# The batch loops of two attention stages written out on four engines

## The chip, the cores and the metric

The kernel runs on one NeuronCore of one Trainium2 chip. The metric is device time in microseconds (us) for one launch; before the change the median of three runs is 2386.48 us (2385.92 to 2396.76).

The engines are named as the profile names them: PE (TensorE, with PEld for its weight loads), DVE (VectorE), ACT (ScalarE), POOL (GpSimd) and SP (SyncE). A "q" behind a name (PEldq, DVEq) means the engine's sequencer: the part that reads the instructions, computes register values and takes branches.

## The reference

The input x is (32, 256, 128) in float32: 32 batches of 256 tokens. Four residual blocks follow one another, each on the layer-normalised x:

```
x = x + attn_a(layernorm(x))   # 16 heads of 8, causal; scores from a per-head mix matrix, with biases
x = x + ffn(layernorm(x))      # mixture of 8 experts, top 2, D=128, F=512, exact gelu, gated
x = x + attn_b(layernorm(x))   # 16 heads of 8, causal inside a window of 128 tokens
x = x + ffn(layernorm(x))      # the same experts and router
```

## The kernel before, in words

x stays in the on-chip memory as 64 tiles of 128 tokens (two per batch). The four blocks run as the stages "a", "f", "b", "g". Each engine has one program of its own that goes through the stages in order; the engines meet at semaphores only, and the order of the work on each of them is written out by hand. There is no planner.

An attention stage is a software pipeline over the 32 batches. On each of PE, DVE, ACT and POOL a function `step(b, ...)` holds everything that the engine does in one step; the parts of one step belong to different batches. In step b, PE takes the scores of batch b (four calls of `pair_round`, L1403 on: masks by L1386, L1395 and L1399, then the products L1431 to L1443, which write the scores of batch b and, for the row maxima, those of batches b+1 and b+2), the probabilities times V of batches b and b-1 (`pv_round`, L1464 and L1467), the projections of batches b+3 and b+1 and the output projection of batch b-2. DVE takes the row maxima (`row_max`, L1011 and L1013), splits the projections of batch b+3 into two parts (`split_qk`, L1021 and L1023, near the end of the step) and does the routing of the expert stage that follows (variance, ranking, slots, the rows for the experts) for batches b-2 to b-5. ACT takes the exponentials (L672) and copies out of PSUM. POOL adds the attention's output to x (L561) and scatters the rows to the experts' buffers (L548, from step 5 on). SP's part is a loop with the small transfers of the maxima (L445); the change does not touch it.

`step` is called for b = -4 to 36, and parts whose batch is outside 0 to 31 are left out of it (`live`). The calls are made in three pieces. Steps -4 to 7 are written out: their batch number is a constant in the program. Steps 8 to 27 are a hardware loop of five iterations, each with four written-out steps in its body (SPAN = 4, the depth of some rings of buffers); there the batch number lies in a register, and semaphore values and addresses are worked out from it by register instructions. Steps 28 to 36 are written out again. PE's is:

```
for b in range(-SPAN, 2 * SPAN):
    free = step(b, b % SPAN, free)
with pe.Fori(2, NB // SPAN - 1) as i:
    for k in range(SPAN):
        free = step(SPAN * i + k, k, free)
for b in range(NB - SPAN, NB + 5):
    free = step(b, b % SPAN, free)
```

with the loop at L1556, and the same on DVE (loop at L1192), ACT (L780) and POOL (L580). The loop's branch back is therefore taken four times in each attention stage and falls through once.

The expert stages "f" and "g" have loops of their own, over 72 tiles of 256 slots (four tiles in a body) and over groups of token tiles; they are not changed.

Of the kernel before, what the change touches and what calls it, by code (L numbers as in the profile page):

```python
# [47 lines left out]
SPAN = 4  # L48
# [133 lines left out]
def build(nc, ins, out, stages=("a", "f", "b", "g")):  # L182
    with ExitStack() as ctx:
        m = Model(nc, ctx, ins, out)
        sb, sem = m.sb, m.sem
        NB, NT = m.batches, m.tiles
# [6 lines left out]
        def live(b):  # L193

            return type(b) is not int or 0 <= b < NB

        def later(b):

            return type(b) is not int or b > 0
# [306 lines left out]
        @block.gpsimd  # L506
        def _(pool):
            n = 0

            def step(ins_):  # L510
                nonlocal n
                n += 1
                ins_.then_inc(s_setup, 1)
                pool.wait_ge(s_setup, n)


            step(pool.memset(v[:], 0.0))
            for par in range(2):
                step(pool.memset(v[:, par, :, :, V_ONE:V_ONE + 1], 1.0))
            step(pool.memset(causal[:], 0.0))  # L520
            step(pool.memset(window[:], 0.0))

            step(pool.affine_select(out=causal[:], in_=causal[:], pattern=[[-1, P]], compare_op=ALU.is_ge,
                                    fill=NEG, base=0, channel_multiplier=1))
            step(pool.affine_select(out=window[:, 1, :], in_=window[:, 1, :], pattern=[[-1, P]],
                                    compare_op=ALU.is_ge, fill=NEG, base=0, channel_multiplier=1))

            step(pool.affine_select(out=window[:, 0, :], in_=window[:, 0, :], pattern=[[1, P]],
                                    compare_op=ALU.is_gt, fill=NEG, base=0, channel_multiplier=-1))

            step(pool.memset(window_kq[:], 0.0))
            step(pool.affine_select(out=window_kq[:, 0, :], in_=window_kq[:, 0, :], pattern=[[1, P]],
                                    compare_op=ALU.is_ge, fill=NEG, base=0, channel_multiplier=-1))
            step(pool.affine_select(out=window_kq[:, 1, :], in_=window_kq[:, 1, :], pattern=[[-1, P]],
                                    compare_op=ALU.is_gt, fill=NEG, base=0, channel_multiplier=1))

            def attention(t):
                a, e = atts[t], follows.get(t)
                if e:
                    pool.sem_inc(e.rows_free, 2)  # L540

                def scatter(r, i, par, j):

                    if j == 0:
                        pool.wait_ge(e.staged, r + 1)
                        pool.sem_inc(e.turns, 1)
                    for c in range(TOP):
                        pool.indirect_dma_start(  # L548
                            out=x_by_slot, in_=rows[:, par, j, c, :], in_offset=None,
                            out_offset=bass.IndirectOffsetOnAxis(ap=slot_now[:, par, c, j:j + 1], axis=0),  # L550
                        ).then_inc(e.scattered[par], 16)
                    if j == QT - 1 and later(r):
                        pool.wait_ge(e.scattered[1 - par], 16 * TOP * QT * (i + par))
                        pool.sem_inc(e.rows_free, 1)

                def add_to_x(b):

                    pool.wait_ge(a.y, b + 1)
                    pool.sem_inc(s_turns, 1)
                    pair = bass.ds(2 * b, QT)  # L560
                    pool.tensor_tensor(x[:, pair, :], x[:, pair, :], y_att[:], ALU.add).then_inc(a.x, 1)  # L561

                def root(r):

                    pool.wait_ge(e.var, VAR_STEPS * r + VAR_STEPS - 1)
                    pool.tensor_tensor(root_now[:], var[:], minus_half[:], ALU.pow).then_inc(e.var, 1)

                def step(b, i, k):

                    if live(b - 2):  # L570
                        add_to_x(b - 2)
                        if e:
                            root(b - 2)
                    if e and live(b - 5):
                        for j in range(QT):
                            scatter(b - 5, i, (k - 5) % 2, j)

                for b in range(-SPAN, 2 * SPAN):
                    step(b, (b - 5) // 2, b % SPAN)
                with pool.Fori(2, NB // SPAN - 1) as i:  # L580
                    for k in range(SPAN):
                        step(SPAN * i + k, 2 * i + (k - 5) // 2, k)
                for b in range(NB - SPAN, NB + 5):
                    step(b, (b - 5) // 2, b % SPAN)

            def moe(t):
                e = moes[t]

                def store(i, par):
                    pool.wait_ge(e.y, i + 1 + RING)  # L590
                    pool.tensor_tensor(y[:, par], y[:, par], y_prob[:, par].unsqueeze(2).to_broadcast([P, ST, D]),  # L591
                                       ALU.mult).then_inc(e.scaled, 1)
                    pool.wait_ge(e.scaled, i + 1)
                    pool.sem_inc(e.turns, 1)
                    for s_ in range(ST):
                        pool.indirect_dma_start(  # L596
                            out=y_by_token, in_=y[:, par, s_, :], in_offset=None,
                            out_offset=bass.IndirectOffsetOnAxis(ap=y_row[:, par, s_:s_ + 1], axis=0),
                        ).then_inc(e.stored[par], 16)
                with pool.Fori(0, SLOT_TILES // RING) as m_:  # L600
                    for par in range(RING):
                        store(RING * m_ + par, par)

                def combine(i, ring):

                    pool.wait_ge(e.fetched[ring], 16 * TOP * (i + 1))
                    pool.tensor_tensor(y_in[:, ring, 0], y_in[:, ring, 0], y_in[:, ring, 1], ALU.add
                                       ).then_inc(e.scaled, 1)
                with pool.Fori(0, NT // CHUNK // CHUNKS) as i:
                    for ring in range(CHUNKS):  # L610
                        combine(i, ring)

            for t in stages:
                (attention if t in atts else moe)(t)
# [3 lines left out]
        def _(act):  # L618
# [40 lines left out]
            def attention(t):  # L659
# [115 lines left out]
                    if e and live(b - 2):  # L775
                        copy_xrT(b - 2)

                for b in range(-SPAN, 2 * SPAN):
                    step(b, b % SPAN)
                with act.Fori(2, NB // SPAN - 1) as i:  # L780
                    for k in range(SPAN):
                        step(SPAN * i + k, k)
                for b in range(NB - SPAN, NB + 5):
                    step(b, b % SPAN)

            for t in stages:
# [4 lines left out]
        def _(dve):  # L791
# [170 lines left out]
            def attention(t):  # L962
# [224 lines left out]
                    if e and live(b - 4):  # L1187
                        place(b - 4)

                for b in range(-SPAN, 2 * SPAN):  # L1190
                    step(b, b % SPAN)
                with dve.Fori(2, NB // SPAN - 1) as i:  # L1192
                    for k in range(SPAN):
                        step(SPAN * i + k, k)
                for b in range(NB - SPAN, NB + 5):
                    step(b, b % SPAN)
                dve.wait_ge(a.x, NB)
                dve.drain().then_inc(done(t), 1)
# [7 lines left out]
        def _(pe):  # L1206
# [59 lines left out]
            def attention(t):  # L1266
# [284 lines left out]
                    return free  # L1551

                free = None
                for b in range(-SPAN, 2 * SPAN):
                    free = step(b, b % SPAN, free)
                with pe.Fori(2, NB // SPAN - 1) as i:  # L1556
                    for k in range(SPAN):
                        free = step(SPAN * i + k, k, free)
                for b in range(NB - SPAN, NB + 5):
                    free = step(b, b % SPAN, free)  # L1560

            for t in stages:
# [59 lines left out]
```

## Time and profile before

| what | value |
|---|---|
| median of the runs | 2386.48 us (2385.92 to 2396.76, three runs) |
| the profiled execution | 2384.33 us |
| its span, first to last instruction | 2382.2 us |
| instructions | 56644 |
| PE busy | 1916.3 us (80%) |
| DVE busy | 1650.1 us (69%) |
| ACT busy | 1169.9 us (49%) |
| POOL busy | 826.1 us (35%) |
| mean granted TensorE clock | 0.902 of full speed |

The profile is of one execution. A slice is a fortieth of the span, 59.6 us. "issue" in the chain of waits is time in which an engine waited for nothing that the profile shows. The DMA queues called "instruction" bring the engines' own programs.

### The profile page before, as it was taken

What the parts mean: (1) busy time and instruction counts of PE and PEld (TensorE: products, weight loads), DVE (VectorE), ACT (ScalarE), POOL (GpSimd) and SP (SyncE); (2) the same over time, 40 slices, a digit from 0 to 9 for tenths busy, and PEclk for the clock granted to TensorE, in tenths of its full rate; (3) what the DMA queues carried; (4) which work ended last, traced back from release to release, by engine and by line L of the source; (5) the groups of instructions that cost most, each with busy time, mean ns of one, the idle gap of its engine ahead of it and who ended that gap; (6) DMA issues with size and microseconds to landing.
All of it is one profiled execution on the core that took longest, in us unless ns stands there. A gap on an engine that the chain in (4) does not pass through costs nothing.

```text
span 2382.2 us, 56644 instructions
## 1 busy us (share of the span) xinstructions
PE 1916.3 (80%) x18888; PEld 1429.7 (60%) x18888; DVE 1650.1 (69%) x4757; ACT 1169.9 (49%) x2094; POOL 826.1 (35%) x863
## 2 busy tenths in 40 slices
PE   2888887888886599999458888888888838999990
PEld 1455545545554599999424545444444428999990
DVE  4468867766776677777654677777767766777772
ACT  1456545544553366666215555455545525666660
POOL 0002212212224466666500022222222254666664
PEclk9699979878898799999758999999999968999995
DMA  3000000000000577666610000000000016776667
GB/s 99 3 3 17 17 12 18 17 12 17 12 17 22 176 227 231 232 231 227 181 31 2 3 17 17 16 11 15 16 11 15 17 50 220 228 235 230 225 211 218
DMA packets 127735, 211.96 MB, mean 89 GB/s; under 512 B 16456, under 2 KB 97994, under 8 KB 127178
## 3 DMA queue, kind: packets, MB, share of 16 engines
q1 hardware_dynamic: 109898, 172.74, 22.8%
q0 software_dynamic: 17408, 35.95, 4.4%
q8 instruction: 96, 1.57, 0.3%
q10 hardware_dynamic: 256, 1.07, 0.2%
q14 instruction: 77, 0.63, 0.1%
HBM read 167.49 MB, written 42.24 MB: 88 GB/s over the span
## 4 chain that ended last, share of the span: by engine, by line
PE 37%; issue 24%; POOL 15%; DVE 14%; ACT 6%; DMA 2%; DVEq 1%; POOLq 0%; SPq 0%; ACTq 0%
POOL y_by_token L596 10%; PE ps_scores L1395 6%; DVE negmax L1011 5%; PE ps_scores L1386 4%; PE ps_o L1464 4%; PE ps_scores L1431 4%; POOL probs L591 4%; PE ps_scores L1439 3%; DVE negmax L1013 3%; PE ps_scores L1399 3%; ACT probs L672 2%; PE ps_work L1347 2%; PE ps_o L1467 2%; PE ps_scores L1487 2%; PE ps_work L1325 1%
## 5 line engine op out<-in xcount | busy, mean ns | idle before, releaser
L1011 DVE TENSOR_REDUCE negmax<-ps_scores 128x4 f32<-128x512 f32 x256 | 177.1, 692 | 348.2 <-PE ps_scores L1439 332.4
L596 POOL DMA_INDIRECT y_by_token<-probs,y_row x288 | 339.7, 1180 | 164.8 <-POOL probs L591 117.3
L672 ACT ACTIVATE probs<-ps_scores 128x1536 f32<-128x1536 f32 x256 | 372.0, 1453 | 25.9 <-PE ps_scores L1443 25.8
L636 ACT ACTIVATE gelu<-ps_scores,w 128x256 f32<-128x256 f32 x576 | 242.0, 471 | 244.4 <-PE ps_scores L1232 243.2
L895 DVE SCALAR_TENSOR_TENSOR probs<-ps_scores,w,gelu 128x256 f32<-128x256 f32 x576 | 252.3, 479 | 153.2 <-ACT gelu L636 153.2
L1230 PE MATMUL ps_scores<-moe_hi 128*128 128x256 f32 x1152 | 351.0, 305 | 4.0 <-DVE moe_lo L918 4.0
L548 POOL DMA_INDIRECT x_by_slot<-rows,slot_now x256 | 257.7, 1007 | 273.5 <-DVE rows L1148 209.8
L1232 PE MATMUL ps_scores<-moe_hi,moe_lo 128*128 128x256 f32 x1152 | 326.6, 283 | 0.0
L1231 PE MATMUL ps_scores<-moe_lo,moe_hi 128*128 128x256 f32 x1152 | 326.4, 283 | 0.0
L1013 DVE TENSOR_REDUCE negmax<-ps_scores 128x4 f32<-128x1024 f32 x256 | 311.0, 1215 | 0.0
L1241 PE MATMUL ps_scores<-w,probs 128*128 128x128 f32 x2304 | 304.3, 275 | 2.0 <-DVE probs L895 2.0
L561 POOL TENSOR_TENSOR x<-x,y_att 128x256 f32 (+1 forms) x64 | 46.9, 733 | 710.9 <-ACT y_att L727 710.8
L1241 PEld LDWEIGHTS ps_scores<-w,probs 128*128 128x128 f32 x2304 | 282.8, 192 | 2.4 <-DVE probs L895 2.4
L1230 PEld LDWEIGHTS ps_scores<-moe_hi 128*128 128x128 f32 x1152 | 220.9, 192 | 4.8 <-DVE moe_lo L918 4.8
L1431 PEld LDWEIGHTS ps_scores<-qk_stack 24*128 24x128 f32 x1024 | 149.3, 201 | 124.1 <-issue 124.1
L1231 PEld LDWEIGHTS ps_scores<-moe_lo,moe_hi 128*128 128x128 f32 x1152 | 221.6, 192 | 0.0
L1232 PEld LDWEIGHTS ps_scores<-moe_hi,moe_lo 128*128 128x128 f32 x1152 | 220.5, 191 | 0.0
L1431 PE MATMUL ps_scores<-qk_stack 24*128 24x256 f32 x1024 | 204.2, 321 | 0.0
L1435 PE MATMUL ps_scores<-qk_stack 26*128 26x256 f32 x1024 | 199.8, 315 | 2.1 <-issue 2.1
L913 DVE TENSOR_TENSOR moe_lo<-w,moe_hi 128x1024 fp32r<-128x1024 f32 x144 | 176.5, 1226 | 31.2 <-ACT moe_hi L625 22.9
L1439 PE MATMUL ps_scores<-qk_stack 24*128 24x128 f32 x1024 | 184.6, 302 | 0.0
L1443 PE MATMUL ps_scores<-qk_stack 26*128 26x128 f32 x1024 | 180.1, 296 | 0.0
(213 smaller groups left out, 4501.1 us busy)
## 6 DMA issues: line engine op xcount, KB each, us to landing
w<-in_experts SPq DMA_DIRECT2D x144, 836.0 KB, 4.4
x_slots<-x_by_slot SPq DMA_DIRECT2D x144, 130.0 KB, 4.4
w<-y_by_token SPq DMA_DIRECT2D x64, 256.0 KB, 3.9
y_by_token<-probs,y_row POOLq DMA_INDIRECT x288, 3.2
qk_stack<-negmaxT SPq DMA_DIRECT2D x256, 8.0 KB
x_by_slot<-rows,slot_now POOLq DMA_INDIRECT x256, 2.4
out<-x SPq DMA_DIRECT2D x4, 1024.0 KB, 9.7
x_by_slot<-in_no_rows ACTq DMA_DIRECT2D x8, 130.0 KB, 3.5
```

The source lines that it names most:

```text
L548: pool.indirect_dma_start(out=x_by_slot, in_=rows[:, par, j, c, :], in_offset=None, out_offset=bass.IndirectOffsetOnAxis(ap=slot_now[:, pa ...
L596: pool.indirect_dma_start(out=y_by_token, in_=y[:, par, s_, :], in_offset=None, out_offset=bass.IndirectOffsetOnAxis(ap=y_row[:, par, s_:s ...
L672: nc.scalar.activation(probs[:, u % 2, :], scores, ACT.Exp).then_inc(a.exp, 1)
L895: last = nc.vector.scalar_tensor_tensor(hid[:, par % 2, c, :], ps_up(c), w[:, par, B_UP + c:B_UP + c + 1], gelu[:, c, :], ALU.add, ALU.mult)
L1011: nc.vector.tensor_reduce(negmax[:, 0, u ^ 1, :], ps[:, 0, :].rearrange("p (j k) -> p j k", j=G), AX.X, ALU.max, negate=True).then_inc(a.m ...
L1013: nc.vector.tensor_reduce(negmax[:, 1, u, :], ps[:, 1:3, :].rearrange("p a (j k) -> p (a j) k", j=2), AX.X, ALU.max, negate=True).then_inc ...
L1230: mm(out_c, w_hi[:, par % 2, cols], hi, start=True, stop=False)
L1231: mm(out_c, w_hi[:, par % 2, cols], lo, start=False, stop=False)
L1232: last = mm(out_c, w_lo[:, par % 2, cols], hi, start=False, stop=True)
L1241: last = mm(ps_y[par % 2][:, s_, :], hid[:, par % 2, c, s_ * P:(s_ + 1) * P], w[:, par, W_DOWN + c * D:W_DOWN + (c + 1) * D], start=(c == ...
L1431: to_max = mm(maxima[:, wide[0], wide[1]], q_stack[at, kn, j, P:S], k_stack[at, kn, j, :], start=False, stop=True, skip_group_check=True)
L1439: to_max = mm(maxima[:, 0, near], q_stack[at, kn, j, 0:P], k_stack[at, kn, j, 0:P], start=False, stop=True, skip_group_check=True)
```

## The change

In each of the four engines' attention functions the three pieces become one Python loop over all steps, so that steps 8 to 27 are written out with constants as well. The function `step`, its order and its waits stay as they are; SP's program and both expert stages stay as they are.

```diff
@@ gpsimd
-                for b in range(-SPAN, 2 * SPAN):
-                    step(b, (b - 5) // 2, b % SPAN)
-                with pool.Fori(2, NB // SPAN - 1) as i:
-                    for k in range(SPAN):
-                        step(SPAN * i + k, 2 * i + (k - 5) // 2, k)
-                for b in range(NB - SPAN, NB + 5):
+                for b in range(-SPAN, NB + 5):
                     step(b, (b - 5) // 2, b % SPAN)
@@ scalar
-                for b in range(-SPAN, 2 * SPAN):
-                    step(b, b % SPAN)
-                with act.Fori(2, NB // SPAN - 1) as i:
-                    for k in range(SPAN):
-                        step(SPAN * i + k, k)
-                for b in range(NB - SPAN, NB + 5):
+                for b in range(-SPAN, NB + 5):
                     step(b, b % SPAN)
@@ vector
-                for b in range(-SPAN, 2 * SPAN):
-                    step(b, b % SPAN)
-                with dve.Fori(2, NB // SPAN - 1) as i:
-                    for k in range(SPAN):
-                        step(SPAN * i + k, k)
-                for b in range(NB - SPAN, NB + 5):
+                for b in range(-SPAN, NB + 5):
                     step(b, b % SPAN)
@@ tensor
                 free = None
-                for b in range(-SPAN, 2 * SPAN):
-                    free = step(b, b % SPAN, free)
-                with pe.Fori(2, NB // SPAN - 1) as i:
-                    for k in range(SPAN):
-                        free = step(SPAN * i + k, k, free)
-                for b in range(NB - SPAN, NB + 5):
+                for b in range(-SPAN, NB + 5):
                     free = step(b, b % SPAN, free)
```

## Rows read from the trace of the kernel before

**Rows 1.** The page, TensorE's clock in 40 slices (9 is full speed).
```profile
PEclk9699979878898799999758999999999968999995
```

**Rows 2.** The page, chain that ended last, shares of the span by engine.
```profile
PE 37%; issue 24%; POOL 15%; DVE 14%; ACT 6%; DMA 2%; DVEq 1%; POOLq 0%; SPq 0%; ACTq 0%
```

**Rows 3.** Line L1021, once a step, in four stretches: count, ns min/median/max, first and last start.
```profile
L1021 DVE CAST qk_hi<-qk x4: 415/458/499, 176.8 to 233.8; 128x512 fp32r<-128x512 f32 x4
...
L1021 DVE CAST qk_hi<-qk x21: 415/417/499, 233.8 to 678.7; 128x512 fp32r<-128x512 f32 x21
...
L1021 DVE CAST qk_hi<-qk x4: 416/416/417, 1355.0 to 1416.5; 128x512 fp32r<-128x512 f32 x4
...
L1021 DVE CAST qk_hi<-qk x21: 415/417/419, 1416.5 to 1850.9; 128x512 fp32r<-128x512 f32 x21
```

**Rows 4.** Line L1021, the four steps of stage a that follow a branch back.
```profile
L1021 DVE CAST qk_hi<-qk x2: 415/416/417, 316.9 to 348.1; 128x512 fp32r<-128x512 f32 x2
...
L1021 DVE CAST qk_hi<-qk x2: 417/420/422, 405.7 to 434.6; 128x512 fp32r<-128x512 f32 x2
...
L1021 DVE CAST qk_hi<-qk x2: 416/416/417, 497.9 to 526.8; 128x512 fp32r<-128x512 f32 x2
...
L1021 DVE CAST qk_hi<-qk x2: 417/418/418, 590.1 to 621.1; 128x512 fp32r<-128x512 f32 x2
```

**Rows 5.** Line L1556, TensorE's branch, stage a and then stage b.
```profile
L1556 PEldq COMPARE_BRANCH  x5: 83/3652/3800, 316.0 to 677.9; - x5
...
L1556 PEldq COMPARE_BRANCH  x5: 76/208/211, 1498.6 to 1850.1; - x5
```

**Rows 6.** The chain in order of time, stage a: start, us, what.
```profile
316.79 3.07 issue
```

**Rows 7.** Stretches: us, busy (count) by engine, granted clock, DMA share, GB/s.
```profile
153.00:286.00 133.00, 111.33 (x1404) 71.70 (x1397) 107.68 (x331) 78.09 (x131) 31.50 (x34) 1.00 0.04 14
...
409.00:426.00 17.00, 15.07 (x109) 8.50 (x111) 8.51 (x28) 6.58 (x9) 1.13 (x2) 0.51 0.01 2
...
1286.00:1416.00 130.00, 113.03 (x1267) 65.71 (x1270) 88.94 (x250) 70.83 (x118) 19.41 (x23) 1.00 0.03 9
```

**Rows 8.** Line L1464, TensorE, stretch 344 to 404 and then 409 to 426.
```profile
L1464 PE MATMUL ps_o<-probs,v x96: 379/391/404, 347.1 to 400.9; 128*32 128x256 f32 x96
...
L1464 PE MATMUL ps_o<-probs,v x16: 634/634/635, 414.9 to 422.9; 128*32 128x256 f32 x16
```

**Rows 9.** Line L1021, three pairs of slow steps without a branch, first and last.
```profile
L1021 DVE CAST qk_hi<-qk x3: 415/416/419, 272.7 to 316.9; 128x512 fp32r<-128x512 f32 x3
...
L1021 DVE CAST qk_hi<-qk x3: 416/417/418, 545.9 to 590.1; 128x512 fp32r<-128x512 f32 x3
```

**Rows 10.** Line L1021, the four steps of stage b that follow a branch back.
```profile
L1021 DVE CAST qk_hi<-qk x2: 416/416/417, 1499.5 to 1524.2; 128x512 fp32r<-128x512 f32 x2
...
L1021 DVE CAST qk_hi<-qk x2: 417/418/418, 1586.4 to 1612.2; 128x512 fp32r<-128x512 f32 x2
...
L1021 DVE CAST qk_hi<-qk x2: 416/417/418, 1674.4 to 1700.5; 128x512 fp32r<-128x512 f32 x2
...
L1021 DVE CAST qk_hi<-qk x2: 418/418/419, 1762.6 to 1788.8; 128x512 fp32r<-128x512 f32 x2
```

**Rows 11.** Line L1192, VectorE's branch, and the chain behind it, stage b.
```profile
L1192 DVEq COMPARE_BRANCH  x5: 55/62/63, 1501.3 to 1852.8; - x5
...
1501.39 2.73 issue
```

**Rows 12.** DMA queues in stretches 233:679, 1286:1416, 1498:1850: packets, MB, share.
```profile
q8 instruction: 43, 0.70, 0.7%
...
q8 instruction: 11, 0.18, 0.6%
...
q14 instruction: 20, 0.16, 0.2%
```

**Rows 13.** A stretch as in rows 7, one loop iteration of stage b.
```profile
1498.00:1585.00 87.00, 72.58 (x802) 42.14 (x802) 63.72 (x201) 45.27 (x78) 22.17 (x24) 0.98 0.04 14
```

## The prediction

> **What bounds the kernel now.** I read the page's slices first. TensorE's granted clock is at full speed in most of the second attention stage (b) and in the expert stages, and below it in nearly every slice of the first attention stage (a) [rows 1]. The chain of waits puts 24% of the span down to "issue", time in which an engine waited for nothing that the profile shows [rows 2]. Both point at how the programs are fed rather than at the arithmetic.
>
> Next the pace of the steps. L1021 on VectorE runs once per step, so the distances between its starts are step times. In stage a the last three written-out steps with all routing work in them take (233.8 - 176.8) / 3 = 19.0 us each; the 20 steps of the loop take 678.7 - 233.8 = 444.9 us, 22.2 each [rows 3]. In stage b it is (1416.5 - 1355.0) / 3 = 20.5 us, and (1850.9 - 1416.5) = 434.4 us for 20, 21.7 each [rows 3]. Written out and looped steps do the same work, so the trace already holds a sample of the changed program.
>
> Where the loop loses it in stage a: the four steps behind a branch back take 31.2, 28.9, 28.9 and 31.0 us, 120.0 together [rows 4]. TensorE's branch itself takes 3.65 us in the median, up to 3.80 [rows 5], and stands on the chain as 3.07 us of issue [rows 6]. Behind it the granted clock is 0.51 for a stretch of 17 us, where the 133 us before the first fall had 1.00 [rows 7]; these are the levels of 1.2 and 2.4 GHz. The same matmul at L1464 takes 634 ns there against 391 ns [rows 8]. So a stall of under 4 us costs some 10. In three of the five iterations there is also a pair of slow steps ahead of the branch, 316.9 - 272.7 = 44.2 us for two, and the same in the last [rows 9]; no branch is near when it begins, only a fall of the clock. The other 10 steps share 444.9 - 120.0 - 3 x 44.2 = 192.3 us, 19.2 each.
>
> In stage b TensorE's branch takes 0.21 us [rows 5]. The steps behind it still take 24.7, 25.8, 26.1 and 26.2 us, 102.8 together [rows 10], since VectorE, whose branch lasts 0.06 us, then stands 2.73 us in issue, and that is on the chain [rows 11]. The other 16 steps share 331.6 us, 20.7 each.
>
> What the stall is: the queue that brings 16 KB pieces of program moved 43 of them during stage a's loop and 11 in 130 written-out us of stage b [rows 12]. In the 352 us of stage b's loop the queue view has no row for it at all; only the other instruction queue has one, with 20 packets [rows 12]. TensorE's body stays resident in stage b and is brought again on each round in stage a; VectorE's is brought again in both. A straight run of code was brought ahead of need: the first 130 us of stage b ran so at clock 1.00 and 20.5 us per step [rows 3, 7].
>
> The Trainium skill (Runtime: NRT & Kernel Launch, Instruction fetch mechanics) says that a taken branch to code outside a window of two pages forces a fetch before execution goes on, and that crossing a block in straight code is mostly hidden. One iteration of stage b issues 1,604 matmuls and weight loads [rows 13], far more than two such pages by that page's figure of 256 instructions each, and yet TensorE's branch misses nothing there [rows 5, 12]. By the rule TensorE would gain four more stalls in stage b; by the row it gains none, and the sum follows the row.
>
> **The change part by part.** Removed are four taken branches on each of four engines in each of two stages, with the refetches behind them, and the register instructions of 40 steps. Added is straight code to be brought once. Nothing is moved past any queue; SP's transfers (L445) and POOL's scatters (L548) are issued in the same order, somewhat sooner.
>
> Stage a, branches: 120.0 - 4 x 19.0 = 44.0 us. The stalls of TensorE and VectorE lie over each other there, so they are taken together, as the whole excess of those steps. Bounds: the bare stall, 4 x 3.07 = 12.3 us, if the clock fell in any case, and 44.0 us if all of it hangs on the stall. The two levels of L1464 and the 17 us behind the stall make the second the nearer; I take 44.0.
>
> Stage a, the other steps of the loop: 10 x (19.2 - 19.0) = 2.3 us from register work gone. Bounds 0 and 4; taken 2.3.
>
> Stage a, the three pairs of slow steps: excess 3 x (44.2 - 38.0) = 18.6 us. Between all of it gone, if the register work and the state left by the branch bring on the fall, and twice as much of it, if longer undisturbed running only gives more occasions. The first of these falls comes 133 us into an undisturbed stretch [rows 7, 9], the others sooner after a branch. A fall in nearly every 130 us would be three over the 20 steps. I leave it as it is: 0.
>
> Stage b, branches: 102.8 - 4 x 20.5 = 20.8 us, bounds 4 x 2.73 = 10.9 and 20.8; the steps there show directly what the stall costs, so 20.8. The other steps: 331.6 - 16 x 20.5 = 3.6 us; bounds 0 and 3.6; taken 3.6.
>
> Fetching in stage b is new for TensorE: at 11 pieces in 130 us [rows 12] some 35 for the 20 steps. From below 0: hidden behind some 12 us of matmuls each. From above a stall like stage a's, 3.65 us each, 128 us. Taken 0, since the written-out steps of the same stage, with the same fetches, are the 20.5 us. VectorE's, ACT's and POOL's code is sparser; their cover is the same measured pace. ACT's and POOL's own branches I cost at nothing: with TensorE's and VectorE's stalls gone the whole-step times above hold what they add. What is late next is the ordinary step, TensorE and VectorE in turn, 19.0 and 20.5 us.
>
> Sum: 44.0 + 2.3 + 20.8 + 3.6 = 70.7 us. From the profiled execution's span, 2382.2, that is 2311.5, and from its time, 2384.33, it is 2313.6. The median of the runs shown is 2.2 us above the profiled one, within what runs of this kernel differ by, so I forecast 2314.
>
> **The rivals.**
>
> The falls of the clock go too. For it: the 133 us of stage a [rows 7] and the 130 us of stage b hold none. Against: the first fall of the loop had no branch before it. Another 18.6 us: 2295.
>
> The falls come more often once no branch interrupts. For it: stage a's clock is low in early written-out slices too [rows 1]. Four more, at 6.2 us each, add 24.8: 2338.
>
> The Trainium skill (TensorE: Matmul & The Clock Gate, Loop structure matters more than you think) says that it is the gaps between matmuls, set by the loop nest, that decide whether TensorE stays warm; the trace agrees for the 3 us stall, and shows no gap of that kind before the other three falls.
>
> The other side: the new fetches of TensorE in stage b are not hidden. Place: each of some 35 pieces. Price up to 3.65 us. From 70.7 / 35 = 2.0 us each it takes the whole gain; at full price the kernel takes 2314 + 128 = 2442 us. Against it stand the written-out steps. Part of each fetch would lie behind other work, so I give this rival 2.5 us a piece, 2400.
>
> The change doesn't do what it says: the stall belongs to a buffer's wrap after some 1,600 instructions, not to the branch, and comes back in straight code. Then only register work goes, 6 us: 2380. Against it: the written-out 12 steps before each loop are longer than an iteration, and their last steps are at full pace.
>
> **How the numbers follow.** Forecast (falls about as before) 58%, falls gone 20%, more falls 14%, fetches not hidden 4%, stall stays 4%. The forecast's own range is 2303 to 2328, from half a stall more in stage b to fewer falls. The range to hold 8 in 10 takes in the second and the third: 2290 to 2342. 0.5% is 12 us, about what a measurement of this kernel can tell from no change. Faster by more than that: the first three and a little of the rest, 93%. Within it: 3%. Slower: 4%.
>
> **What would show it.** Right: L1021 at 19.0 us in stage a and 20.5 in stage b with no step of 25 us or more in steps 8 to 27; no branch of 3.6 us on TensorE; no stretch of 2.7 us of issue on VectorE; the 16 KB queue at work all through stage b; 20 steps of stage a in some 399 us and of stage b in 410. The falls are counted in the granted clock. Wrong: clean steps slower than 19.0 and 20.5, gaps spaced as the pieces of code are, or low clock behind no stall in more than a few places.

## The result, and the profile after

The changed kernel takes 2303.75 us (median of four runs, 2300.96 to 2314.31) against 2389.05 us for the kernel before (four runs); the ratio is 0.965, with a 95% interval of 0.9624 to 0.9676. The forecast was 2314 us, between 2290 and 2342.

The profiled execution of the changed kernel took 2314.31 us with a span of 2312.5, 69.7 us less than the span of before. It is the slowest of the four runs; the others had spans of 2299.1, 2299.2 and 2304.7 us.

The page after the change, its span, TensorE's clock in 40 slices, the instruction queues and the chain's shares:

```profile
span 2312.5 us, 53958 instructions
...
PEclk9799999999975999999659999999999959999995
...
q8 instruction: 112, 1.84, 0.3%
...
q14 instruction: 59, 0.48, 0.1%
...
PE 37%; issue 23%; POOL 15%; DVE 15%; ACT 6%; DMA 2%; POOLq 0%; SPq 0%; DVEq 0%; ACTq 0%
```

Stage a fills slices 2 to 13. The clock's row now has a 9 in slices 3 to 11; before, five of these nine slices stood at 7 or 8 [rows 1]. Some 2,700 instructions are gone, nearly all of them register work and branches. "issue" on the chain fell by one point only [rows 2]. More than half of it lies in the two expert stages, which the change does not touch, ahead of GpSimd's indirect transfers: two stretches of them alone hold 142 and 156 of its 532 us. These are the chain's entries by line, for the changed kernel from 820 to 1090 us and from 1950 to 2250 us:

```profile
by line: issue 52.5%; POOL y_by_token L591 33.8%; POOL probs L586 12.6%; POOLq L588 0.6%; POOLq L595 0.5%; POOLq L589 0.3%; POOLq L585 0.0%
...
by line: issue 51.9%; POOL y_by_token L591 34.2%; POOL probs L586 12.6%; POOLq L588 0.6%; POOLq L595 0.5%; POOLq L589 0.3%; POOLq L585 0.0%
```

In the 20 steps of stage a "issue" fell from 13.2% of the chain to 12.5%, in those of stage b from 8.4% to 3.8%.

The step marker, now at L1011, in the 20 steps that were the loop (count, ns, first and last start), then stretches of the same trace (us, busy and count of PE, PEld, DVE, ACT, POOL, granted clock, DMA share, GB/s):

```profile
L1011 DVE CAST qk_hi<-qk x21: 416/487/497, 240.5 to 630.1; 128x512 fp32r<-128x512 f32 x21
...
L1011 DVE CAST qk_hi<-qk x21: 415/416/418, 1370.7 to 1780.6; 128x512 fp32r<-128x512 f32 x21
```

```profile
237.00:326.00 89.00, 75.22 (x949) 48.52 (x949) 74.61 (x232) 53.23 (x89) 24.35 (x27) 1.00 0.05 18
326.00:336.00 10.00, 9.82 (x63) 5.46 (x65) 4.72 (x19) 3.03 (x6) 3.34 (x4) 0.50 0.05 17
336.00:425.00 89.00, 75.14 (x949) 48.53 (x950) 74.80 (x232) 53.23 (x89) 23.45 (x27) 1.00 0.05 17
1240.00:1800.00 560.00, 485.17 (x5456) 281.85 (x5456) 418.94 (x1297) 305.70 (x516) 134.14 (x148) 1.00 0.04 14
```

Stage a's 20 steps take 389.6 us instead of 444.9, stage b's 409.9 instead of 434.4 [rows 3]. That is 55.3 + 24.5 = 79.8 us. Ten of them are given back elsewhere in this execution: stage a's loop part begins 6.7 us later (240.5 against 233.8 us), the way from its end to stage b's loop part is 2.8 us longer (740.6 against 737.8), and what follows stage b's is 0.6 us longer. None of this is in the 40 steps that the change writes out. In the traces of the experiments the start of this part alone lies anywhere from 227.9 to 241.2 us (leaving out the one that adds instructions ahead of it), so a loss of this size is within what executions differ by. The other three runs, 7.8 to 13.4 us shorter in span, were not profiled. In stage b the clock is full for 560 us on end. In stage a it still falls, three times in the 20 steps: behind 89, 89 and 109 us at full speed, and for 10.2, 6.8 and 10.2 us, with no branch anywhere in the stage.

### The profile page after: what moved, and what is told of

The parts are those of the page before. It is cut to its first block, busy times and chain, and to the rows that moved or that the text cites. A ratio compares the mean times of both kernels' runs of the same rounds, so it can differ in the third digit from the quotient of the medians.

```text
span 2312.5 us, 53958 instructions
## 1 busy us (share of the span) xinstructions
PE 1880.2 (81%) x18888; PEld 1413.1 (61%) x18888; DVE 1645.8 (71%) x4757; ACT 1165.2 (50%) x2094; POOL 823.5 (36%) x863
## 4 chain that ended last, share of the span: by engine, by line
PE 37%; issue 23%; POOL 15%; DVE 15%; ACT 6%; DMA 2%; POOLq 0%; SPq 0%; DVEq 0%; ACTq 0%
POOL y_by_token L591 10%; PE ps_scores L1380 6%; DVE negmax L1001 5%; PE ps_scores L1371 4%; PE ps_o L1449 4%; POOL probs L586 4%; PE ps_scores L1416 4%; ACT probs L667 3%; PE ps_scores L1424 3%; DVE negmax L1003 3%; PE ps_scores L1384 2%; PE ps_work L1332 2%; PE ps_o L1452 2%; PE ps_scores L1472 2%; PE ps_work L1310 2%
## 5 line engine op out<-in xcount | busy, mean ns | idle before, releaser
L561 POOL TENSOR_TENSOR x<-x,y_att 128x256 f32<-128x256 f32 x64 | 46.8, 731 | 650.8 <-ACT y_att L722 650.7
L1416 PE MATMUL ps_scores<-qk_stack 24*128 24x256 f32 x1024 | 199.0, 315 | 0.0
L903 DVE TENSOR_TENSOR moe_lo<-w,moe_hi 128x1024 fp32r<-128x1024 f32 x144 | 176.6, 1226 | 27.4 <-ACT moe_hi L620 19.2
L1424 PE MATMUL ps_scores<-qk_stack 24*128 24x128 f32 x1024 | 178.9, 296 | 0.0
```

What stands on the lines that cost most here:

```text
L1416: to_max = mm(maxima[:, wide[0], wide[1]], q_stack[at, kn, j, P:S], k_stack[at, kn, j, :], start=False, stop=True, skip_group_check=True)
L1424: to_max = mm(maxima[:, 0, near], q_stack[at, kn, j, 0:P], k_stack[at, kn, j, 0:P], start=False, stop=True, skip_group_check=True)
```

## The experiments

Twelve kernels ran. Times are medians; ratios are to the kernel before in the same sessions, where its median was 2388.6 to 2392.7 us. "20 steps" are steps 8 to 27 of a stage, by the marker on VectorE, in the profiled execution. They are of one execution each, and executions of one kernel lie some 8 to 35 us apart in time, so a few us between two sums of stage a mean little. Stage b's sums agree within 1 us (409.8 to 410.4) in the five runs that have both engines written out and leave the order of its steps alone.

| what | time us | ratio (95%) | 20 steps a | 20 steps b |
|---|---|---|---|---|
| before | 2389.1 | 1 | 444.9 | 434.4 |
| all four written out | 2303.8 | 0.965 (0.9624 to 0.9676) | 389.6 | 409.9 |
| TensorE alone | 2382.7 | 0.9969 (0.9936 to 1.0001) | 445.7 | 434.1 |
| VectorE alone | 2357.9 | 0.9867 (0.981 to 0.9923) | 423.4 | 424.1 |
| ScalarE and GpSimd alone | 2378.0 | 0.9962 (0.9932 to 0.9992) | 428.3 | 438.0 |
| TensorE and VectorE | 2302.7 | 0.9638 (0.9591 to 0.9685) | 392.9 | 410.2 |
| before, loop bodies shifted on TensorE | 2399.5 | 1.0046 (1.0003 to 1.0089) | 437.3 | 441.6 |
| all, but VectorE in a loop of two steps | 2344.3 | 0.9831 (0.9775 to 0.9888) | 423.3 | 415.6 |
| before, VectorE's loop of two steps | 2377.6 | 0.9931 (0.99 to 0.9963) | 442.9 | 417.6 |
| all, VectorE delayed 0.3 us a step | 2312.6 | 0.9662 (0.9618 to 0.9705) | 396.5 | 410.4 |
| all, four stalls of 2.5 us | 2323.1 | 0.9704 (0.9653 to 0.9756) | 401.6 | 409.8 |
| all, four stalls of 9.9 us | 2361.3 | 0.9895 (0.9835 to 0.9956) | 440.1 | 409.9 |
| all, a wait moved | 2304.2 | 0.9658 (0.9611 to 0.9706) | 397.0 | 411.2 |
| the same, filled | 2338.4 | 0.9779 (0.9732 to 0.9825) | 409.7 | 424.0 |

**TensorE alone.** The change's hunk on TensorE, the other three loops kept.

> Only TensorE's batch loop is written out; VectorE, ScalarE and GpSimd keep theirs. Theory: each of TensorE's and VectorE's stalls costs by itself and they partly cover each other in stage a. TensorE's 3.6 us branch is gone, VectorE's 2.7 us of issue behind its branch stays in both stages. Stage a: the four steps behind a branch fall from 30 us to 23 to 26, so stage a's 20 steps take 410 to 425 us; stage b stays at 430 to 435. Time 2350 to 2370 us. Rival: TensorE's stall is the only one that matters in stage a; then the 20 steps take about 390 us and the time is about 2330.

Measured: ratio 0.9969, next to nothing. The long branch is gone, and yet stage a's 20 steps take 445.7 us. VectorE's stall stands where TensorE's was. VectorE's idle time behind its branch comes first, and then TensorE's; the brackets give its length and what ended it:

```profile
326.70 0.69 DVE L1011 TENSOR_REDUCE negmax<-ps_scores 128x4 f32<-128x512 f32 x1 [3.34 <-issue]
...
327.65 0.55 PE L1347 MATMUL ps_work<-qk_hi,sel 32*128 32x256 f32 x1 [4.11 <-DVE negmax L1011]
```

TensorE now waits 4.11 us for VectorE, longer than the 3.07 us it lost to its own branch [rows 6]. The theory's first half held (steps of 24.2 to 24.9 us behind the branches instead of 28.9 to 31.2); its sum did not, as the other steps got slower by the same amount. The stretch of the loop shows why: the granted clock is as low as before, 0.87. First this kernel, then the kernel before:

```profile
237.00:683.00 446.00, 368.05 (x4029) 227.86 (x4032) 318.86 (x1002) 228.53 (x381) 108.49 (x121) 0.87 0.05 15
...
233.00:678.00 445.00, 370.66 (x4025) 230.35 (x4028) 320.86 (x1001) 227.42 (x381) 108.57 (x121) 0.87 0.05 15
```

In the kernel before, VectorE's own stall had cost next to nothing in stage a. It lay over TensorE's: behind the first branch VectorE stood idle 4.79 us, and what ended this was TensorE's products, not its own code. TensorE's four longest idle times in those 20 steps are the 3.07 to 3.24 us behind its own branches, and the next is 0.90 us.

```profile
323.41 0.69 DVE L1011 TENSOR_REDUCE negmax<-ps_scores 128x4 f32<-128x512 f32 x1 [4.79 <-PE ps_scores L1439]
```

**VectorE alone.** The change's hunk on VectorE, the other three loops kept.

> Only VectorE's batch loop is written out. Theory: stage b's whole gain is VectorE's (TensorE's branch missed nothing there), so its 20 steps take 410 to 416 us; in stage a TensorE's 3.6 us branch stays and keeps most of the loss, 435 to 445 us. Time 2360 to 2375 us. Rival: the register work of TensorE counts for as much as the stalls; then stage b stays above 420.

Measured 2357.9 us, below the 2360 to 2375 of the theory. Stage b: 20.6 to 20.7 us per step, but for one of 22.0 us and one of 30.6 us behind a branch, where TensorE's branch took 4.34 us for once; without that one stage b would be at 414. Stage a: 423.4 us, its steps behind the branch 26.1 to 26.7 us, 7.4 more than a clean step on average, with TensorE's idle 3.1 to 3.3 us there. So stage b's branch loss is VectorE's.

**ScalarE and GpSimd alone.** Their two hunks.

> Only ScalarE's and GpSimd's batch loops are written out. Theory: their bodies stay resident and their register work is hidden; no change, 2389 us within 5, steps of 30 us behind the branches of stage a and 25.7 in stage b stay. Rival: they hold back TensorE's and VectorE's waits after each branch; then those steps shorten by 1 us or more each and the time is 2380 or less.

The median is 11 us below the kernel before, with an interval that leaves 0.1 to 0.7%. The steps behind the branches of stage a are at 26.3 to 29.1 us instead of 28.9 to 31.2, those of stage b at 25.7 to 28.1. The time is the rival's (2380 or less), and so are three of stage a's four steps (1 us or more off); the other and stage b's are not, so neither theory is clearly borne out; the next run settles what it means for the change.

**TensorE and VectorE.** Their two hunks.

> TensorE's and VectorE's batch loops are written out, ScalarE's and GpSimd's stay. Alone, TensorE's gave 0.3% and VectorE's 1.3%, and the whole change 3.5%. Theory: the two together remove both stalls and with them the falls of the clock that either one leaves behind, so this has nearly all of the change: ratio 0.965 to 0.975, 2305 to 2330 us. Rival: the parts add up (0.3 + 1.3 + 0.4 for ScalarE and GpSimd) and the rest was chance or belongs to all four at once: ratio 0.98 or more, 2340 us or more.

Ratio 0.9638 against 0.965 for all four: the whole gain, and well outside what the rival allowed. Alone the two gave 0.3% and 1.3%. The parts don't add up, because each leaves the other's stall in place (the run with VectorE's shorter loop on the kernel before, below, adds what VectorE's loop costs without its stall). With these two written out, nothing measurable is left for ScalarE and GpSimd.

**Loop bodies shifted.** On the kernel before, ahead of stage a on TensorE (the trace has 119 instructions more than before):

```diff
+                if t == "a":
+                    for _ in range(120):
+                        pe.sem_inc(s_spare, 1)
                 pe.wait_ge(a.negmax, 1)
```

> The kernel before with its loops, and 119 sequencer instructions more on TensorE ahead of stage a (increments of a semaphore that nobody waits for, while it waits for its first input anyway). They move the place of both loop bodies in TensorE's program. Theory: whether a body is brought again depends on how many 16 KB pieces it touches; from the times of the fetches stage a's body begins about 100 instructions ahead of a piece's edge and stage b's just behind one, so both change sides: TensorE's branch takes 0.2 us in stage a and 3.6 us in stage b, and the fetches of 16 KB move from stage a's loop to stage b's. Stage a's 20 steps fall to 410 to 425 us, stage b's rise from 434 to 445 to 470. Rival: the miss belongs to the longer body (8 instructions more in stage a), wherever it lies; then both stages stay as they are, 445 and 434 us.

TensorE's branch in stage a and in stage b, and the 16 KB queue in the loops of stage a and stage b:

```profile
L1560 PEldq COMPARE_BRANCH  x5: 76/223/4527, 330.4 to 690.4; - x5
...
L1560 PEldq COMPARE_BRANCH  x5: 83/3557/4001, 1507.4 to 1865.9; - x5
```

```profile
q8 instruction: 15, 0.25, 0.3%
...
q8 instruction: 43, 0.70, 0.7%
```

The two stages changed sides, as they should where the place of the body decides and not its length: the median branch is 0.22 us in stage a and 3.56 in stage b, against 3.65 and 0.21 [rows 5], and the 43 fetches went over to stage b. One branch in stage a still took 4.53 us; why is open. The times followed less than the theory said: 437.3 us for stage a (410 to 425 was forecast) and 441.6 for stage b (445 to 470). With VectorE's stall beside it TensorE's is worth some 7 us a stage by these sums, about 2 us each; by the run of TensorE alone it was worth nothing.

The Trainium skill (Runtime: NRT & Kernel Launch, Instruction fetch mechanics) gives TensorE's instruction memory as 2,048 instructions refilled in blocks of 256. The trace counts 1,742 instructions from branch to branch in stage a and 1,734 in stage b. By an estimate from these counts and the blocks of that section, such a body touches seven blocks when it begins just behind an edge and eight when not, and both outcomes would fit a memory of eight blocks that also brings one ahead. They do not fit the rule of the same section that a taken branch stalls unless its target is in a window of two pages, as the branch back over some seven blocks took 0.22 us; here the measurement decides. The same section of the Trainium skill also gives most other engines 512 instructions; VectorE's body of 373 was brought again on every round all the same, and this measurement decides too.

**VectorE in a shorter loop.** The changed kernel, with VectorE's steps 8 to 27 as

```diff
+                with dve.Fori(SPAN, (NB - SPAN) // 2) as i:
+                    for k in range(2):
+                        step(2 * i + k, k)
```

> TensorE, ScalarE and GpSimd written out as in the changed kernel; VectorE runs steps 8 to 27 as a loop of ten iterations with two steps in its body, not four. Such a body is about 190 instructions instead of 373 and should stay resident: no stall behind the branch, but the register work of a loop stays. Theory: VectorE's cost is the refetch of its long body; then this is near the changed kernel, 2305 to 2325 us, with no idle time of 2 us or more behind VectorE's branch. Rival: the register instructions, which delay the maxima by some 0.4 us a step, are what brings the falls of the clock in stage a; then the time is 2345 or more, near the run with TensorE alone written out.

2344.3 us: on the side of the rival, within 1 us of its bound. The stall is gone, as expected: with two steps in the body, no step of stage b is over 22.3 us. But half of the change's gain is gone too. Register work is left: the way from the chosen probabilities to the variance, from end to end, takes 1.54 to 1.63 us, much as in the loop before, against 1.34 written out, and there are 0.2 to 0.3 us more before the normalisation of the next batch. The largest piece stands where the loop turns back. VectorE is idle 0.53 us ahead of the next maxima there, 0.12 us at the same place in the steps between and 0.04 us written out. TensorE then waits for these maxima 1.29 to 1.46 us behind a turn and 0.88 to 0.95 us in the steps between. VectorE and TensorE at a turn, then TensorE in the step before it:

```profile
397.71 0.69 DVE L1001 TENSOR_REDUCE negmax<-ps_scores 128x4 f32<-128x512 f32 x1 [0.53 <-DVE slot_f L1128]
...
398.81 0.35 PE L1337 MATMUL ps_work<-qk_hi,sel 32*128 32x256 f32 x1 [1.46 <-DVE negmax L1001]
...
378.77 0.35 PE L1337 MATMUL ps_work<-qk_hi,sel 32*128 32x256 f32 x1 [0.95 <-DVE negmax L1001]
```

In the last seven of its nine turns in stage a the step that holds the turn takes 22.8 to 23.9 us and the one between 19.2 to 19.6; in stage b it is mostly 20.8 and 20.5. So most of what this loop costs comes once per turn. This loop is not the one before, which turned four times where this one turns nine. TensorE's waits in a stretch of 180 us of stage a (total us, times, longest), first in this kernel:

```profile
PE ps_work L1337 <- DVE negmax L1001: 9.2, 8, 1.5
...
PE ps_scores L1477 <- DVE negmax L1001: 4.9, 9, 0.7
```

and then in the changed kernel, the same two places:

```profile
PE ps_work L1332 <- DVE negmax L1001: 8.0, 10, 0.9
...
PE ps_scores L1472 <- DVE negmax L1001: 3.7, 9, 0.5
```

The waits for VectorE's maxima are longer: 9.2 / 8 = 1.15 us on average instead of 0.80 at the first place, up to 1.5 us instead of 0.9, and up to 0.7 instead of 0.5 at the second. The granted clock over stage a's 20 steps is 0.89 against 0.96; in the order shorter loop, changed kernel:

```profile
228.00:651.00 423.00, 360.31 (x4024) 226.40 (x4016) 319.47 (x1000) 227.21 (x381) 108.22 (x121) 0.89 0.05 16
```

```profile
240.00:630.00 390.00, 333.64 (x4036) 212.90 (x4024) 317.49 (x1002) 225.36 (x382) 108.40 (x119) 0.96 0.05 17
```

The matmuls are the same; their busy time is 27 us longer, at the lower clock.

**The same shorter loop on the kernel before.**

> The kernel before with all its loops; only VectorE's has two steps in its body (ten iterations) instead of four. Theory: VectorE's stalls go in both stages, TensorE's in stage a and all register work stay: stage b's 20 steps take 414 to 420 us, stage a's 425 to 440; time 2350 to 2375 us. Rival: the stall behind VectorE's branch matters only where TensorE runs on; then stage a stays at 445 and the time is 2370 to 2385.

The queue with the 8 KB pieces of program shows that VectorE's code now stays resident. In stage a's loop it moved 24 pieces in the kernel before and 3 in this one:

```profile
q14 instruction: 24, 0.20, 0.2%
...
q14 instruction: 3, 0.02, 0.0%
```

Stage b: 417.6 us, as forecast. Stage a: 442.9 us, as the rival had it; behind TensorE's branch its steps still take 26.7 to 31.9 us. The median time, 2377.6, is also the rival's; the profiled execution was 14 us faster than that. While TensorE's stall and the rest of the loops stay, taking away VectorE's stall changes next to nothing in stage a, 2 us. Writing VectorE's steps out as well (VectorE alone, above) took another 19.5 us off.

**VectorE delayed without a loop.** The changed kernel, and in `variance`, for batches 6 to 25:

```diff
+                    if 6 <= r < 26:
+                        for _ in range(3):
+                            dve.sem_inc(s_spare, 1)
```

> The changed kernel with three increments more of a semaphore that nobody waits for, on VectorE between the wait for x and the variance, in steps 8 to 27 of both stages. No loop comes back with it. In the loop the way from the chosen probabilities to the variance took 1.53 to 1.83 us, written out 1.34; three increments should put back 0.3 to 0.5 us. Theory: the register work of VectorE's loop costs through just such a short delay on the way to the next maxima, in stage a by more falls of the clock; the time rises by 15 to 40 us, to 2320 to 2345 us, and most of it lies in stage a. Rival: the short delay costs only itself, at most 40 steps x 0.4 = 16 us, equally in both stages, 2305 to 2319 us.

The way to the variance became 1.64 us, 0.30 more, as in the loop. The median rose by 9 us only, inside the rival's range; by the ratios to the kernel before, 0.9662 against 0.965 with overlapping intervals, it is 3 us, so the cost is not clear of the spread of the runs. Of the two sums, stage a's rose by 6.9 us and stage b's by 0.5, which is the theory's order and not the rival's. One such delay is not the 41 us that the shorter loop costs. By the trace of the shorter loop the slow steps are those that hold its turns; what there belongs to the branch and what to register work was not separated.

**Stalls put back on TensorE.** The changed kernel, with n = 70 and then 22:

```diff
+                    if t == "a" and b in (12, 16, 20, 24):
+                        for _ in range(n):
+                            pe.sem_inc(s_spare, 1)
                     free = step(b, b % SPAN, free)
```

> The changed kernel with 70 more sequencer instructions on TensorE (increments of a semaphore that nobody waits for, some 51 ns each, 3.6 us) ahead of steps 12, 16, 20 and 24 of stage a, where the loop had its branch. Theory as predicted: a stall of that size costs some 10 us each, by way of the clock: 2303 + 40 = 2344 us. Rival, from the runs so far: TensorE's stall alone costs 7 us (the steps of 26.1 to 26.7 us where only VectorE was written out), and some falls that would have come anyway are taken up in it: 2320 to 2330 us. Second rival: TensorE's stall is absorbed, under 2315 us.

> The changed kernel with 22 such increments on TensorE ahead of steps 12, 16, 20 and 24 of stage a; 70 of them made an idle time of 9.9 us and steps of 31.6 to 37.2 us, so 22 make about 3.1 us, as the branch back did. Theory: the price of the stall is itself and some 3 to 4 us of slow clock behind it, 7 us each, as where VectorE alone was written out (26.1 to 26.7 us): 2303 + 28 = 2331 us, less what the falls that come anyway would have cost. Rival, the term of the prediction: 11 us each, 2347 us.

An increment reads 0.05 us in the trace, but in a row of them one starts every 0.15 us on TensorE, so the first run's stalls were far longer than meant. The first matmul behind one, with 70 and with 22 of them, and the total for the four of the second:

```profile
326.54 0.58 PE L1385 MATMUL ps_scores<-causal,ident_bf 128*128 128x256 bf16 x2 [9.83 <-issue]
```

```profile
314.66 0.38 PE L1385 MATMUL ps_scores<-causal,ident_bf 128*128 128x256 bf16 x2 [2.48 <-issue]
```

```profile
PE ps_scores L1385 <- issue: 10.1, 4, 2.6
```

Four stalls of 9.9 us made stage a's 20 steps 50.5 us longer, 12.6 each; four of 2.5 us made them 12.0 us longer, 3.0 each, with steps of 21.4, 25.3, 26.9 and 23.9 us where they lie (by the medians of the runs it is 19 us, 4.8 each). So a stall of TensorE put back here costs itself and 0.5 to 2.7 us (by the medians 2.3 to 4.5), and not three times itself. In the second run it takes the place of falls of the clock that come anyway: its four steps are 21.9 us over clean ones, 5.5 each, but of the other 16 only one is over 19.0 us, at 20.7, where the changed kernel has three slow ones with 11.3 us together. The theory of the second run said 2331 us less what those falls cost, which is 2320 with the 11.3 us; measured were 2323. The prediction's 11 us a stall was too high by far.

**A wait moved, and filled.** The changed kernel, in `pair_round`:

```diff
-                        if r == 0:
-                            pe.wait_ge(a.stack, 4 * n + 4)
                         if r or later(n):
                             pe.wait_ge(a.max, 8 * n + 2 * r)
...
                         mask_near(maxima, causal[:])
+                        if r == 0:
+                            pe.wait_ge(a.stack, 4 * n + 4)
```

and in the second run, ahead of the wait in `negmax_round`, eight times

```diff
+                        mm(ps_xrT[:, 0:S].rearrange("p (j c) -> p j c", j=2), ident_bf[:],
+                           causal[:].unsqueeze(1).to_broadcast([P, 2, P]), start=True, stop=True,
+                           skip_group_check=True)
```

> The changed kernel; in pair_round, where the maxima of a new batch begin, the wait for the copied stacks stands behind the masks' matmuls instead of ahead of them (the masks do not read the stacks; the bank that the stacks' products used keeps its own wait). In the trace of the changed kernel TensorE stands idle 0.99 us per step at this place, and the masks' 1.4 us come after it on the chain. Theory: each step of both stages gets 0.5 to 1.0 us shorter and the falls of the clock rarer: 2240 to 2280 us. Rival: the product matmuls behind the masks wait for the same copy, and the next maxima hang on VectorE: under 0.2 us a step, 2295 us or more.

> The kernel with the later wait, and in each step eight bfloat16 matmuls of 256 columns (some 0.1 us each) whose result nobody reads, ahead of the transposes of the maxima, where TensorE now stands idle 0.97 to 1.32 us per step. Theory: the later wait shortened the clean steps to 18.7 and 20.0 us and lost it again to more falls of the clock; with the idle time filled the falls get rare, and the time is 2260 to 2290 us. Rival: the filling matmuls are on the way of the step and cost 0.3 us or more each step, and the falls stay: 2300 us or more.

The clean steps of the first became 18.7 and 20.0 us, from 18.9 and 20.5. The time stayed at 2304.2 us, as many more steps ran at 20.3 and 21.6. Stage a and stage b of it, and stage b of the changed kernel:

```profile
230.00:627.00 397.00, 341.72 (x4032) 212.68 (x4024) 314.22 (x1001) 227.84 (x382) 108.13 (x120) 0.94 0.05 17
1359.00:1770.00 411.00, 364.70 (x4004) 210.55 (x4000) 313.76 (x1001) 227.20 (x381) 110.10 (x121) 0.97 0.05 16
```

```profile
1370.00:1780.00 410.00, 355.23 (x4004) 206.44 (x4000) 315.57 (x1002) 224.59 (x381) 109.94 (x121) 1.00 0.05 16
```

Stage b's clock, 1.00 before, is 0.97 now. The 0.99 us of idle time ahead of the masks went, and the wait for the maxima behind them grew; TensorE's waits in 100 us of stage b, the changed kernel and the one with the moved wait:

```profile
PE ps_scores L1380 <- ACT qk_stack L691: 4.9, 5, 1.0
...
PE ps_scores L1472 <- DVE negmax L1001: 2.1, 5, 0.4
```

```profile
PE ps_scores L1472 <- DVE negmax L1001: 5.2, 5, 1.4
```

Two idle times became one longer one, and with it came the falls; that the one caused the other is argued from this pair of runs. Filling lengthened the step by what it put in, 20.0 to 20.8 us in stage b, left an idle time of 1.0 us at the same place, and the falls stayed: the rival's forecast. Neither beats the changed kernel.

## Why the prediction was right, and where its steps were not

The whole: 2314 us forecast, 2303.75 measured. The direction, the range and the size (70.7 us forecast for the profiled execution, 69.7 measured in one of after, 85 between the medians) came out. They rested on one reading, that written-out steps before the loop are a sample of the changed program [rows 3]. It held: clean steps are 18.9 us in stage a (19.0 forecast) and 20.5 in stage b. The other sign that the prediction started from, 24% of the chain in "issue", said less than it took from it: more than half of that lies in the expert stages and stayed.

Stage b: forecast 434.4 - 24.4 = 410.0 us for the 20 steps, measured 409.9. VectorE as the cause is confirmed by the run of VectorE alone and by its shorter loop on the kernel before (417.6). New fetches on TensorE hide: 33 pieces in stage b's 20 steps (35 forecast), at full clock and no step longer.

```profile
q8 instruction: 33, 0.54, 0.5%
```

Stage a: forecast 398.6, measured 389.6. The term that was mis-sized is "the three pairs of slow steps, 0". Falls of the clock stayed, three in the 20 steps as forecast, but they cost 23.2, 21.6 and 23.2 us for a step of 18.9, 11.3 us in all where the pairs cost 18.6. A pair of [rows 9] was two slow steps, 21.0 and 23.2 us; written out, a fall makes one. The rest, some 2 us, is 0.1 us per step.

The step that failed is the account of what stage a's 44.0 us are made of: "a stall of under 4 us costs some 10", by the clock. The runs say otherwise. A stall of 2.5 us put back costs 3 to 5. With VectorE written out, the steps behind TensorE's own branch are 7.4 us over clean ones, and writing TensorE out too takes 30.5 us off stage a, 7.6 a branch. Why that is more than the 3 to 5 was not separated; the branch's idle time is longer, 3.1 to 3.3 us, and TensorE's register work goes with it. The rest of the 11 us by which the steps behind a branch were longer hangs on VectorE's loop, though not on its stall: that lay over TensorE's, as the prediction said, and was worth 2 us there, while VectorE's whole loop was worth 21.5. TensorE's loop was worth nothing while VectorE's stall stood behind it, and both together give 52. The prediction took all of this as the excess of the step, so the sum came right with a wrong account behind it, and that is luck in part; a forecast for one engine alone by the same account would have missed.

The second is "the other steps of the loop", register work gone, 2.3 + 3.6 = 5.9 us. VectorE's loop of two steps, without a stall, costs 41 us by the medians (2344.3 against 2303.8), 34 in stage a and 6 in stage b. It turns more often than the loop before, so not all of this was in the kernel before; there, VectorE's loop without its stall was worth 19.5 us in stage a (442.9 against 423.4), against 2.3 in the sum. That this stood unseen in the excess of the steps behind the branches is argued, and not shown. ScalarE and GpSimd at nothing was right.

The forecast for the profiled execution's time was 2313.6 us and the changed kernel's is 2314.3. That they are so close is luck: the 9 us that stage a did better were lost again in code that the change does not touch. The median is 10 us lower; that those runs kept the 9 us is likely and not shown.

Of the rivals, "falls gone" did not come (three remain), nor did "more falls" or fetches that are not hidden, and the shifted bodies show that the stall belongs to the branch and the place of its target, not to a buffer's wrap.

## What to carry to other kernels

Where part of a loop's steps is written out already, their pace is the forecast for the rest; take it from steps with all work in them, and compare sums over the whole loop. A taken branch cost some 3 us of the engine's time here when its body was not resident, and on TensorE that depended on where the body lies; look at the time behind the branch as well as at the branch, and at the instruction queue's packets. Engines that feed each other hide each other's stalls: undo them together before calling one harmless. And take out the stall alone before giving it the whole cost of a loop: in stage a VectorE's was worth 2 us of the 21.5 that its loop cost.

## What the runs showed that was not expected

Once the stalls are gone, much of what moves stage a's time is how often TensorE's clock falls. Changes that moved 0.2 to 0.5 us of idle time per step changed that: with the moved wait the clean steps were shorter and the time stayed (0.9658 against 0.965). A fall costs 2.7 to 4.3 us of a step in the changed kernel, and 1.6 with the moved wait, where the falls are shorter and more. What exactly brings one on stays open; the runs show only that two idle times joined into one longer (1.4 us against 1.0 and 0.4) go with more of them, in stage b too, where there were none, and that slow steps with idle times of 1.3 to 1.5 us come with the turns of VectorE's shorter loop.

The Trainium skill (TensorE: Matmul & The Clock Gate, A second HAM failure mode: psum-queue depth-cycling) tells of a kernel whose clock oscillates by short idles between groups of matmuls, without any long wait. The traces of stage a without a stall agree, with idle times of 1.5 us or less and a granted clock of 0.89 to 0.96; stage b of the changed kernel has idle times of up to 0.99 us too and keeps its clock at 1.00.

A loop on VectorE costs more than the trace's busy times show, as register instructions and branches are not counted there: 0.2 to 0.5 us on one short way of a step in the kernel before, 0.5 us of idle time at each turn, and 1.7% of the kernel for a loop of two steps whose code stays resident.

The branch of TensorE took 4.5 us once in a loop whose other branches took 0.2 (the shifted bodies, stage a), and 4.3 us once with VectorE written out, in stage b. The cause was not found.
